# A selective-scan phase whose loop body covers one or three groups of rows, with three PSUM slots that rotate under it

## The chip, the cores and the metric

One Trainium2 (trn2) chip, one of its cores. The metric is the device time of one execution of the whole program, in microseconds (us). The program is a four-layer image network; this case is about one phase of its second layer.

## What is computed

The input is a batch of B = 16 images with 96 channels of 56 x 56 pixels (L = 3136 positions). Layer 1 holds a selective state-space scan. Cut to what matters:

```python
xs = jnp.stack([x_hw, x_wh, x_hw[..., ::-1], x_wh[..., ::-1]], axis=1)   # 4 directions, 192 channels
dts = softplus(...)                    # B, C: 16 states each
A = -jnp.exp(A_log)
def step(h, inp):
    x_t, dt_t, B_t, C_t = inp
    dA = jnp.exp(dt_t[..., None] * A)
    h = dA * h + (dt_t * x_t)[..., None] * B_t[:, :, None, :]
    return (h, jnp.einsum('bkdn,bkn->bkd', h, C_t))
_, ys = jax.lax.scan(step, h0, seq)    # over the 3136 positions
```

The other layers (a gated convolution, the rest of this block, two Fourier mixers with MLPs) are untouched by the change.

## The kernel before, in words

`scan_phase` works through T = 3B = 48 turns, one for each image b and group j of 128 rows (3b + j is the turn's number k). A turn has two directions d (0 forwards, 1 backwards along L). In each, the positions are cut into NSC = 4 chunks of SC = 784, and in each chunk there are NS = 16 states, so S = 64 steps for each direction, each a tile of 128 x 784. The kernel takes the steps in groups of four, G = 16 groups for each direction and 32 for each turn. The four steps of a group are called FIRST, BY_POOL, SECOND and THIRD.

For every step five things are done:

- TensorE replicates the row B of that state over 128 partitions with two bf16 matmuls into a PSUM slot (`replicate_b`, L1412 to L1418). `psB` has three slots of two banks each (L1287).
- u*B is formed. For FIRST, SECOND and THIRD VectorE multiplies in place in the slot (`times_b`, L1518 to L1523). For BY_POOL ScalarE copies B out of PSUM to `bsb` (`copy_b`, L1462 to L1465) and GpSimd multiplies there (L1562 to L1565); its slot then takes the decay.
- ScalarE makes the decay exp(dt*A) (`decay`, L1467 to L1477).
- VectorE scans (`scan`, L1525 to L1543): one tensor_tensor_scan of 784 positions; each adds 1 to the semaphore `h_ready`.
- GpSimd multiplies h by C (`times_c`, L1567 to L1573), where C comes by DMA into a ring of 16 tiles, and TensorE adds the products up over the states in `psY` (`add_up`, L1420 to L1431).

SyncE issues all loads (`replicate_c`, `load`); ScalarE's queue stores y.

The order of the work is written out by hand: each engine runs its own `group(k, d, g, earlier)` for all groups in turn. VectorE's group is the multiplies FIRST and SECOND, the scans FIRST and BY_POOL, the multiply THIRD, the scans SECOND and THIRD (L1545 to L1554). TensorE's (L1433 to L1447) is: wait for the slot of BY_POOL's B and fill it, add up an earlier step, fill FIRST's slot, wait for ScalarE's copy and fill SECOND's slot (the one that was copied from), add up two steps, fill THIRD's slot, add up one step.

Which slot a step has, and which earlier scan has to be done before it is filled, comes from `turn_of`, `slot` and `freed_by`:

```python
PG = 2 * G
turn_of = [g % 3 for g in range(PG - 1)] + [2]
...
return (turn_of[g % PG] + {FIRST: 0, BY_POOL: 2, SECOND: 1, THIRD: 0}[role]) % 3
```

`turn_of` gives 0, 1, 2, 0, 1, 2 and so on over the 32 groups of a turn. Since 32 is no multiple of 3, group 31 has 2 where the row would go on with 1, so that group 0 of the next turn, with 0, follows in the usual rotation. For every group but the last, `freed_by` puts TensorE's first fill after the scan BY_POOL of the group before (the value is 3), FIRST's fill after its scan SECOND (2), and ScalarE's decay into the slot after its scan THIRD (1). For group 31 the three values are 1, 3 and 2: its first fill waits for scan THIRD of group 30, FIRST's for scan BY_POOL, and ScalarE's decay for scan SECOND. In TensorE's group these are L1436 and L1439:

```python
pe.wait_ge(h_ready, freed(k, d, g, -1))
replicate_b(k, d, g, BY_POOL, slot(d * G + g, SECOND))
earlier(add_up, 5)
pe.wait_ge(h_ready, freed(k, d, g, FIRST))
```

`by_groups` (L1338 to L1357) runs turn 0 as straight code and the other 47 as a device loop, `eng.Fori(1, T)`, whose body is one turn. Each of TensorE, ScalarE, VectorE and GpSimd has its own copy of that loop; SyncE has a loop over images (L1400), whose body is three turns already. The loop's 47 passes have 46 jumps back; turn 1 is reached from turn 0 without one.

Of the kernel before, what the change touches and what calls it, by code (L numbers as in the profile page):

```python
# [12 lines left out]
ACT = mybir.ActivationFunctionType  # L13
# [26 lines left out]
def after(q):  # L40

    return q + 1 + AHEAD
# [1227 lines left out]
def scan_phase(nc, B, dt_dram, u_dram, b_dram, bc_dram, a_dram, sel_dram, w, y_dram):  # L1270


    with Phase(nc, "scan") as p:
# [33 lines left out]
        y_rows = y_dram.rearrange("b j p l -> (b j) p l")  # L1307

        G = S // 4
        PG = 2 * G  # L1310
        FIRST, BY_POOL, SECOND, THIRD = range(4)
        turn_of = [g % 3 for g in range(PG - 1)] + [2]

        def slot(g, role):

            return (turn_of[g % PG] + {FIRST: 0, BY_POOL: 2, SECOND: 1, THIRD: 0}[role]) % 3

        def freed_by(g, at):

            for back in range(0 if at == THIRD else 1, 4):  # L1320
                for role in (THIRD, SECOND, BY_POOL, FIRST):
                    if (back > 0 or role < at) and slot(g - back, role) == (slot(g, SECOND) if at == -1 else slot(g, at)):
                        return 4 * back - role
            raise AssertionError

        def freed(k, d, g, at):

            return after((2 * k + d) * S + 4 * g - freed_by(d * G + g, at))

        def multiplied(k, d, g, role):  # L1330

# [6 lines left out]
        def by_groups(eng, group, lag):  # L1338


            def turn(k):
                for d in range(2):
                    for g in range(G):
                        def earlier(step, back, d=d, g=g):
                            i = 4 * g - back
                            if i >= 0:
                                step(k, d, i)
                            elif d == 1:
                                step(k, 0, S + i)
                            elif not isinstance(k, int):  # L1350
                                step(k - 1, 1, S + i)
                        group(k, d, g, earlier)
            turn(0)
            with eng.Fori(1, T) as k:
                turn(k)
            for step in lag:
                step(T - 1, 1)  # L1357
        block = p.block()
# [47 lines left out]
        @block.tensor  # L1406
        def _(pe):
            pe.sem_inc(b_ready, AHEAD)
            pe.sem_inc(hc_used, AHEAD)
            pe.wait_ge(const, 16)  # L1410

            def replicate_b(k, d, g, role, out):  # L1412
                i = 4 * g + role
                c, n = i // NS, i % NS
                t0 = span(d, c)
                for lo, hi in parts:
                    mm = pe.matmul(psB[:, out, lo:hi], sel[d][:, n, :], brow[d][:, t0 + lo:t0 + hi], start=True, stop=True)  # L1417
                mm.then_inc(b_ready, 1)  # L1418

            def add_up(k, d, i):  # L1420
                c, n, q = i // NS, i % NS, (2 * k + d) * S + i
                t0 = span(d, c)
                if n == 0:
                    pe.wait_ge(y_copied, room((2 * k + d) * NSC + c, 1))
                    if d == 1:
                        for lo, hi in parts:
                            pe.matmul(psY[:, lo:hi], ident[:], y[:, t0 + lo:t0 + hi], start=True, stop=False)
                pe.wait_ge(hc_ready, after(q))
                for lo, hi in parts:
                    mm = pe.matmul(psY[:, lo:hi], ident[:], hc[:, i % CR, lo:hi], start=n == 0 and d == 0, stop=n == NS - 1)  # L1430
                mm.then_inc(hc_used, 1)  # L1431

            def group(k, d, g, earlier):  # L1433
                if g == 0:
                    pe.wait_ge(loaded[d], landed(k, LOADS))
                pe.wait_ge(h_ready, freed(k, d, g, -1))  # L1436
                replicate_b(k, d, g, BY_POOL, slot(d * G + g, SECOND))
                earlier(add_up, 5)
                pe.wait_ge(h_ready, freed(k, d, g, FIRST))  # L1439
                replicate_b(k, d, g, FIRST, slot(d * G + g, FIRST))  # L1440
                pe.wait_ge(bsb_ready, after(copied(k, d, g)))
                replicate_b(k, d, g, SECOND, slot(d * G + g, SECOND))
                earlier(add_up, 4)
                earlier(add_up, 3)
                pe.wait_ge(h_ready, freed(k, d, g, THIRD))
                replicate_b(k, d, g, THIRD, slot(d * G + g, THIRD))
                earlier(add_up, 2)  # L1447

            def rest(k, d):
                for i in range(S - 5, S):  # L1450
                    add_up(k, d, i)
            by_groups(pe, group, [rest])

        @block.scalar
        def _(act):
# [3 lines left out]
            for c in range(NSC):  # L1459
                act.sem_inc(stored[c], 16)  # L1460

            def copy_b(k, d, g):  # L1462
                act.wait_ge(b_ready, after(4 * copied(k, d, g)))
                act.wait_ge(h_ready, room((2 * k + d) * S + 4 * g + BY_POOL, 4))
                act.activation(bsb[:], psB[:, slot(d * G + g, SECOND), 0:SC], ACT.Copy).then_inc(bsb_ready, 1)  # L1465

            def decay(k, d, g, role):  # L1467
                i = 4 * g + role
                c, n = i // NS, i % NS
                t0 = span(d, c)  # L1470
                if role == BY_POOL:
                    act.wait_ge(h_ready, freed(k, d, g, BY_POOL))
                    out = psB[:, slot(d * G + g, BY_POOL), 0:SC]
                else:
                    act.wait_ge(h_ready, after((2 * k + d) * S + i - {FIRST: 2, SECOND: 3, THIRD: 3}[role]))
                    out = da[:, (3 * g + {FIRST: 0, SECOND: 1, THIRD: 2}[role]) % 2]
                act.activation(out, dt[d][:, t0:t0 + SC], ACT.Exp, bias=0.0, scale=at[d][:, n:n + 1]).then_inc(da_ready, 1)  # L1477
# [16 lines left out]
                act.wait_ge(y_copied, after((2 * k + 1) * NSC + c))  # L1494
                act.dma_start(y_rows[k, :, t0:t0 + SC], y[:, t0:t0 + SC]).then_inc(stored[NSC - 1 - c], 16)

            def group(k, d, g, earlier):
                if g == 0:
                    act.wait_ge(loaded[d], landed(k, LOADS))
                copy_b(k, d, g)  # L1500
                earlier(keep, 5)
                decay(k, d, g, FIRST)
                decay(k, d, g, BY_POOL)
                decay(k, d, g, SECOND)
                earlier(store, 5)
                decay(k, d, g, THIRD)

            def rest(k, d):
                keep(k, d, S - 1)
# [3 lines left out]
        @block.vector  # L1513
        def _(dve):
            dve.sem_inc(db_ready, AHEAD)
            dve.sem_inc(h_ready, AHEAD)

            def times_b(k, d, g, role):  # L1518
                i = 4 * g + role
                t0 = span(d, i // NS)  # L1520
                dve.wait_ge(b_ready, after(4 * copied(k, d, g) + {FIRST: 1, SECOND: 2, THIRD: 3}[role]))
                db = psB[:, slot(d * G + g, role), 0:SC]
                dve.tensor_tensor(db, u[d][:, t0:t0 + SC], db, ALU.mult).then_inc(db_ready, 1)  # L1523

            def scan(k, d, g, role):  # L1525
                i = 4 * g + role
                c, n, q = i // NS, i % NS, (2 * k + d) * S + i
                dve.wait_ge(da_ready, after(q))
                dve.wait_ge(hc_ready, room(q, NS))
                ps = psB[:, slot(d * G + g, role), 0:SC]  # L1530
                if role == BY_POOL:
                    dve.wait_ge(dbsb_ready, after(copied(k, d, g)))
                    decay, db = ps, bsb
                else:
                    m = multiplied(k, d, g, role)
                    dve.wait_ge(db_ready, after(m))
                    decay, db = da[:, (3 * g + {FIRST: 0, SECOND: 1, THIRD: 2}[role]) % 2], ps
                way = slice(None, None, -1) if d else slice(None)
                last = 0 if d else SC - 1
                if c > 0:  # L1540
                    dve.wait_ge(h_ready, room(q, NS))
                dve.tensor_tensor_scan(h[:, n, way], decay[:, way], db[:, way],  # L1542
                                       0.0 if c == 0 else h[:, n, last:last + 1], ALU.mult, ALU.add).then_inc(h_ready, 1)  # L1543

            def group(k, d, g, earlier):  # L1545
                if g == 0:
                    dve.wait_ge(loaded[d], landed(k, LOADS))
                times_b(k, d, g, FIRST)
                times_b(k, d, g, SECOND)
                scan(k, d, g, FIRST)  # L1550
                scan(k, d, g, BY_POOL)
                times_b(k, d, g, THIRD)
                scan(k, d, g, SECOND)
                scan(k, d, g, THIRD)  # L1554
            by_groups(dve, group, [])

        @block.gpsimd
        def _(pool):
# [13 lines left out]
                c = hc[:, i % CR]  # L1572
                pool.tensor_tensor(c, h[:, n], c, ALU.mult).then_inc(hc_ready, 1)  # L1573

            def group(k, d, g, earlier):
                if g == 0:
                    pool.wait_ge(loaded[d], landed(k, LOADS))
                times_b(k, d, g)
# [1077 lines left out]
```

## Time and profile before

| | us |
|---|---|
| time, median of 3 runs (lowest, highest) | 27289.27 (27255.41, 27307.91) |
| profiled execution, its own time | 27266.85 |
| profiled execution, span of the core | 27265.0 |
| VectorE busy | 22117.0 (81%) |
| TensorE matmul busy | 20807.1 (76%) |
| GpSimd busy | 16455.0 (60%) |
| ScalarE busy | 13770.4 (51%) |
| mean granted TensorE clock | 0.931 |

The profile is one execution of the whole program. Times of day in it count from the start of the span. The busy shares are means over all phases; the scan phase is only the part from about 6370 to 21480 us. The idle time before an instruction is put down to whatever its engine was released by. "issue" means that the profile shows nothing that the engine waited for. PEld is the load of weights, shown apart from the matmuls.

### The profile page before, as it was taken

How to read it: one execution, taken by the hardware profiler on the slowest of the kernel's cores; microseconds unless marked ns; L12 is line 12 of the kernel's file. 1: busy time of each engine (PE TensorE's matmuls, PEld its weight loads, DVE VectorE, ACT ScalarE, POOL GpSimd, SP SyncE). 2: the span in 40 equal slices, each digit the busy share in tenths (PEclk: the TensorE clock that was granted, in tenths of full speed). 3: DMA queues.
4: the chain of work that ended last, by engine and by line, in shares of the span. 5: the costliest groups of instructions: out<-in, count | busy, mean ns of one | idle time of the engine just before them, and what ended most of it. 6: DMA issues, size and time to landing. Idle time of an engine off the chain costs nothing. (4 is left out here: it accounts for less than half of the span.)

```text
span 27265.0 us, 288925 instructions
## 1 busy us (share of the span) xinstructions
PE 20807.1 (76%) x70907; PEld 10424.8 (38%) x70907; DVE 22117.0 (81%) x21752; ACT 13770.4 (51%) x17463; POOL 16455.0 (60%) x9444
## 2 busy tenths in 40 slices
PE   6888898776777777777777777777777368978888
PEld 2333343222333333333333333333333123575575
DVE  7777503888999999999999999999999763466676
ACT  4555514885444444444444444444444245545556
POOL 5666100006999999999999999999999420002003
PEclk9888999888999999999999999999999789987988
DMA  1000545778888888888888888888888893345435
GB/s 40 15 15 14 122 104 140 235 233 212 196 197 197 194 197 196 195 197 197 192 197 197 194 198 197 193 197 197 194 198 197 222 241 85 98 94 84 112 79 89
DMA packets 2000470, 4328.84 MB, mean 159 GB/s; under 512 B 654263, under 2 KB 927447, under 8 KB 1945722
## 3 DMA queue, kind: packets, MB, share of 16 engines
q1 hardware_dynamic: 1962586, 4162.02, 67.5%
q10 hardware_dynamic: 36096, 147.74, 1.7%
q8 instruction: 542, 8.88, 0.2%
q14 instruction: 1246, 10.21, 0.2%
HBM read 3507.55 MB, written 801.75 MB: 158 GB/s over the span
## 5 line engine op out<-in xcount | busy, mean ns | idle before, releaser
L1573 POOL TENSOR_TENSOR scan_c_then_hc<-scan_h,scan_c_then_hc 128x784 f32<-128x784 f32 x6144 | 11221.3, 1849 | 701.9 <-DVE scan_h L1542 697.1
L1430 PE MATMUL scan_psY<-scan_c_then_hc,scan_ident 128*128 128x512 f32 (+1 forms) x24576 | 8988.2, 498 | 0.7 <-POOL scan_c_then_hc L1573 0.7
L1477 ACT ACTIVATE scan_da<-scan_dt,scan_at 128x784 f32<-128x784 f32 x4608 | 4345.4, 943 | 3959.2 <-DVE scan_h L1542 3959.2
L1542 DVE TENSOR_TENSOR_SCAN scan_h<-scan_da,scan_h,scan_psB 128x784 f32<-128x784 f32 x3456 | 6215.9, 1823 | 0.0
L1417 PE MATMUL scan_psB<-scan_brow,scan_sel 96*128 96x512 bf16 (+1 forms) x12288 | 2906.4, 339 | 3964.9 <-DVE scan_h L1542 3613.5
L1430 PEld LDWEIGHTS scan_psY<-scan_c_then_hc,scan_ident 128*128 128x128 f32 x24576 | 4394.7, 192 | 3695.8 <-issue 3050.6
L1565 POOL TENSOR_TENSOR scan_b_then_db<-scan_u,scan_b_then_db 128x784 f32<-128x784 f32 x1536 | 2847.6, 1854 | 4005.7 <-ACT scan_b_then_db L1465 4005.7
L1523 DVE TENSOR_TENSOR scan_psB<-scan_u,scan_psB 128x784 f32<-128x784 f32 x4608 | 4263.0, 953 | 477.6 <-PE scan_psB L1417 477.5
L1417 PEld LDWEIGHTS scan_psB<-scan_brow,scan_sel 96*128 96x128 bf16 x12288 | 850.9, 99 | 6004.7 <-DVE scan_h L1542 5366.3
L1465 ACT ACTIVATE scan_b_then_db<-scan_psB 128x784 f32<-128x784 f32 x1536 | 1266.1, 824 | 2747.1 <-PE scan_psB L1417 2747.1
L2428 POOL TENSOR_TENSOR output_tiny<-output_bq 128x1 f32<-128x1 f32 x224 | 95.0, 424 | 4209.2 <-DVE output_h L2480 4209.2
L1542 DVE TENSOR_TENSOR_SCAN scan_h<-scan_psB,scan_h,scan_b_then_db 128x784 f32<-128x784 f32 x1152 | 2090.1, 1814 | 0.0
L1542 DVE TENSOR_TENSOR_SCAN scan_h<-scan_da,scan_psB 128x784 f32<-128x784 f32 x1152 | 2004.7, 1766 | 0.0
L1477 ACT ACTIVATE scan_psB<-scan_dt,scan_at 128x784 f32<-128x784 f32 x1536 | 1409.5, 918 | 1106.6 <-DVE scan_h L1542 1106.6
L701 DVE SCALAR_TENSOR_TENSOR l_psD<-l_grid,l_wdw,l_psD 128x896 f32<-128x896 f32 (+1 forms) x1280 | 1328.3, 1038 | 420.7 <-PE l_psD L465 386.5
L581 POOL TENSOR_TENSOR l_tap_sum<-l_tap_sum,l_taps 128x896 f32<-128x896 f32 (+1 forms) x640 | 1220.5, 1907 | 29.2 <-ACT l_taps L522 1.2
L465 PE MATMUL l_psD<-l_grid,l_diag 128*128 128x448 f32 x2240 | 1100.8, 639 | 154.0 <-ACT l_h L531 136.8
L570 POOL TENSOR_TENSOR l_grid<-l_up,l_dil 128x448 f32<-128x448 f32 (+1 forms) x560 | 620.5, 1108 | 987.0 <-ACT l_up L507 773.5
L1111 PE MATMUL dt_psT<-dt_raw,dt_wdt 128*128 128x448 f32 x1344 | 753.4, 710 | 470.9 <-ACT dt_raw L1131 470.4
L931 PE MATMUL conv_ps<-conv_x,conv_band 112*112 112x424 f32 (+3 forms) x2688 | 982.8, 528 | 31.7 <-DMA conv_band<-dw_pad 31.7
L465 PEld LDWEIGHTS l_psD<-l_grid,l_diag 128*128 128x128 f32 x2240 | 481.4, 225 | 775.5 <-issue 521.2
L522 ACT ACTIVATE l_taps<-l_grid,l_wdw 128x896 f32<-128x896 f32 (+1 forms) x640 | 590.2, 944 | 364.6 <-POOL l_tap_sum L581 364.1
(251 smaller groups left out, 27037.5 us busy)
## 6 DMA issues: line engine op xcount, KB each, us to landing
scan_c_then_hc<-bc_rows SPq DMA_DIRECT2D x3072, 784.0 KB, 9.0
scan_dt<-dt SPq DMA_DIRECT2D x384, 392.0 KB
scan_u<-u SPq DMA_DIRECT2D x384, 392.0 KB
dt<-dt_dt SPq DMA_DIRECT2D x96, 896.0 KB, 4.2
u<-dt_u SPq DMA_DIRECT2D x96, 896.0 KB, 5.9
spectrum_y<-first_step SPq DMA_DIRECT2D x64, 1218.0 KB
y<-scan_y ACTq DMA_DIRECT2D x192, 392.0 KB, 8.3
scan_brow<-b_rows SPq DMA_DIRECT2D x384, 147.0 KB
```

The lines of the kernel that those rows point to most:

```text
L465: mm = pe.matmul(psD[:, cc % 4, :, 0:W], diag[:, t, k], grid[:, (t + s * NT) % 2, r0:r0 + 8, k % 3:k % 3 + W], start=k == 0, stop=k == TAP ...
L581: pool.tensor_tensor(acc, acc, taps[:, n - 1, 0:8 * nc_], ALU.add).then_inc(tap_added, 1)
L701: v.scalar_tensor_tensor(a, grid[:, (t + s * NT) % 2, r0:r0 + 8 * nc_, k % 3:k % 3 + W], wdw[:, t, k:k + 1], a, ALU.mult, ALU.add).then_in ...
L931: mm = pe.matmul(out[:, :, lo:lo + n_], band[s][:, k], x[s][:, bs, lo + d:lo + d + n_], start=j == 0, stop=j == KSZ - 1)
L1417: mm = pe.matmul(psB[:, out, lo:hi], sel[d][:, n, :], brow[d][:, t0 + lo:t0 + hi], start=True, stop=True)
L1430: mm = pe.matmul(psY[:, lo:hi], ident[:], hc[:, i % CR, lo:hi], start=n == 0 and d == 0, stop=n == NS - 1)
L1465: act.activation(bsb[:], psB[:, slot(d * G + g, SECOND), 0:SC], ACT.Copy).then_inc(bsb_ready, 1)
L1477: act.activation(out, dt[d][:, t0:t0 + SC], ACT.Exp, bias=0.0, scale=at[d][:, n:n + 1]).then_inc(da_ready, 1)
L1523: dve.tensor_tensor(db, u[d][:, t0:t0 + SC], db, ALU.mult).then_inc(db_ready, 1)
L1542: dve.tensor_tensor_scan(h[:, n, way], decay[:, way], db[:, way], 0.0 if c == 0 else h[:, n, last:last + 1], ALU.mult, ALU.add).then_inc(h ...
L1565: pool.tensor_tensor(bsb[:], u[d][:, t0:t0 + SC], bsb[:], ALU.mult).then_inc(dbsb_ready, 1)
L1573: pool.tensor_tensor(c, h[:, n], c, ALU.mult).then_inc(hc_ready, 1)
```

## The change

The rotation of the slots gets a period of 96 groups, which three divides, and the loop's body becomes three turns. `w = (2 * j + d) * G + g`, with j the place of the turn in its three, numbers the groups 0 to 95. `turn_of` is gone, and so `freed_by` gives 3, 2 and 1 for every group. Turns 0 to 2 are straight code, then `eng.Fori(1, B)` runs 15 passes of three turns with k = 3b + j.

```diff
         G = S // 4
-        PG = 2 * G
+        PG = 6 * G
         FIRST, BY_POOL, SECOND, THIRD = range(4)
-        turn_of = [g % 3 for g in range(PG - 1)] + [2]
-
-        def slot(g, role):
-
-            return (turn_of[g % PG] + {FIRST: 0, BY_POOL: 2, SECOND: 1, THIRD: 0}[role]) % 3
+        assert PG % 3 == 0
+
+        def slot(w, role):
+
+            return (w + {FIRST: 0, BY_POOL: 2, SECOND: 1, THIRD: 0}[role]) % 3
...
-        def freed(k, d, g, at):
-
-            return after((2 * k + d) * S + 4 * g - freed_by(d * G + g, at))
+        def freed(k, d, g, w, at):
+
+            return after((2 * k + d) * S + 4 * g - freed_by(w, at))
...
-            def turn(k):
+            def turn(k, j):
                 for d in range(2):
                     for g in range(G):
...
-                            elif not isinstance(k, int):
+                            elif not isinstance(k, int) or k > 0:
                                 step(k - 1, 1, S + i)
-                        group(k, d, g, earlier)
-            turn(0)
-            with eng.Fori(1, T) as k:
-                turn(k)
+                        group(k, d, g, (2 * j + d) * G + g, earlier)
+            for j in range(3):
+                turn(j, j)
+            with eng.Fori(1, B) as b:
+                for j in range(3):
+                    turn(3 * b + j, j)
...
-            def group(k, d, g, earlier):
+            def group(k, d, g, w, earlier):
                 if g == 0:
                     pe.wait_ge(loaded[d], landed(k, LOADS))
-                pe.wait_ge(h_ready, freed(k, d, g, -1))
-                replicate_b(k, d, g, BY_POOL, slot(d * G + g, SECOND))
+                pe.wait_ge(h_ready, freed(k, d, g, w, -1))
+                replicate_b(k, d, g, BY_POOL, slot(w, SECOND))
                 earlier(add_up, 5)
-                pe.wait_ge(h_ready, freed(k, d, g, FIRST))
-                replicate_b(k, d, g, FIRST, slot(d * G + g, FIRST))
+                pe.wait_ge(h_ready, freed(k, d, g, w, FIRST))
+                replicate_b(k, d, g, FIRST, slot(w, FIRST))
```

The remaining hunks hand w through the helpers of the other engines in the same way. Within a turn no instruction changes its place. What changes is what stands between one turn and the next. On TensorE, before the change, this is the end of the loop's body, with the last fill and the last adding up of group 31 (`scan_psB` is the three slots, `scan_psY` the sums), followed by the jump to the body's first row:

```order
L1445 REGISTER_ALU
L1417 MATMUL scan_psB<-scan_brow,scan_sel 128x512
L1417 MATMUL scan_psB<-scan_brow,scan_sel 128x272
L1428 REGISTER_ALU
L1430 MATMUL scan_psY<-scan_c_then_hc,scan_ident 128x512
L1430 MATMUL scan_psY<-scan_c_then_hc,scan_ident 128x272
L1354 REGISTER_ALU
L1354 COMPARE_AND_BRANCH
```

The body's first rows, to which it jumps, and which turn 0 reaches straight:

```order
L1354 ISA
L1436 ISA
L1417 MATMUL scan_psB<-scan_brow,scan_sel 128x512
L1417 MATMUL scan_psB<-scan_brow,scan_sel 128x272
L1428 ISA
L1430 MATMUL scan_psY<-scan_c_then_hc,scan_ident 128x512
```

After the change, on TensorE, the same edge of two turns inside the body (lines are those of the changed kernel, two higher):

```order
L1447 REGISTER_ALU
L1419 MATMUL scan_psB<-scan_brow,scan_sel 128x512
L1419 MATMUL scan_psB<-scan_brow,scan_sel 128x272
L1432 MATMUL scan_psY<-scan_c_then_hc,scan_ident 128x512
L1432 MATMUL scan_psY<-scan_c_then_hc,scan_ident 128x272
L1437 ISA
L1438 ISA
L1419 MATMUL scan_psB<-scan_brow,scan_sel 128x512
L1419 MATMUL scan_psB<-scan_brow,scan_sel 128x272
L1430 REGISTER_ALU
L1432 MATMUL scan_psY<-scan_c_then_hc,scan_ident 128x512
L1432 MATMUL scan_psY<-scan_c_then_hc,scan_ident 128x272
```

The branch is gone from it, and two rows of register work (ISA) remain. TensorE's loop body grows from 697 to 2082 such rows; the count of register rows for each turn stays the same to within three. The jump back stands at the end of every third turn.

## Rows read from the trace of the kernel before

**Rows 1.** The page: head line, and busy time with instructions of each engine.

```profile
span 27265.0 us, 288925 instructions
PE 20807.1 (76%) x70907; PEld 10424.8 (38%) x70907; DVE 22117.0 (81%) x21752; ACT 13770.4 (51%) x17463; POOL 16455.0 (60%) x9444
```

**Rows 2.** Windows (length, busy by engine, granted clock, DMA share, GB/s): phase; 31 groups.

```profile
6370.00:21480.00 15110.00, 11219.75 (x37615) 5374.50 (x37616) 14658.65 (x10750) 7181.27 (x8060) 13932.14 (x7677) 0.98 0.88 196
...
12661.90:12961.00 299.10, 223.94 (x761) 107.31 (x760) 295.76 (x217) 145.13 (x164) 280.95 (x155) 1.00 0.91 201
```

**Rows 3.** Source L1523, VectorE's multiplies: what they sat idle for, us, times.

```profile
  PE scan_psB L1417: 477.5, 95
```

**Rows 4.** VectorE's timeline, group 30 of turn 19 to group 0 of turn 20.

```profile
12632.78 1.82 DVE L1523 TENSOR_TENSOR scan_psB<-scan_u,scan_psB 128x784 f32<-128x784 f32 x2
...
12638.89 3.56 DVE L1542 TENSOR_TENSOR_SCAN scan_h<-scan_da,scan_h,scan_psB 128x784 f32<-128x784 f32 x2
12646.65 1.86 DVE L1523 TENSOR_TENSOR scan_psB<-scan_u,scan_psB 128x784 f32<-128x784 f32 x2 [4.20 <-PE scan_psB L1417]
...
12652.78 3.58 DVE L1542 TENSOR_TENSOR_SCAN scan_h<-scan_da,scan_h,scan_psB 128x784 f32<-128x784 f32 x2
12661.90 1.86 DVE L1523 TENSOR_TENSOR scan_psB<-scan_u,scan_psB 128x784 f32<-128x784 f32 x2 [5.54 <-PE scan_psB L1417]
```

**Rows 5.** TensorE's timeline over the same two places.

```profile
12642.51 0.84 PE L1417 MATMUL scan_psB<-scan_brow,scan_sel 96*128 96x512 bf16 x2 [4.27 <-DVE scan_h L1542]
...
12650.66 1.48 PE L1430 MATMUL scan_psY<-scan_c_then_hc,scan_ident 128*128 128x512 f32 x4
12658.01 0.83 PE L1417 MATMUL scan_psB<-scan_brow,scan_sel 96*128 96x512 bf16 x2 [5.87 <-issue]
...
12661.24 0.94 PE L1417 MATMUL scan_psB<-scan_brow,scan_sel 96*128 96x512 bf16 x4
```

**Rows 6.** VectorE's timeline: phase start; first stalls of both kinds; last ones.

```profile
6367.74 2.06 DVE L1523 TENSOR_TENSOR scan_psB<-scan_u,scan_psB 128x784 f32<-128x784 f32 x2 [26.14 <-PE scan_psB L1417]
...
6667.45 1.86 DVE L1523 TENSOR_TENSOR scan_psB<-scan_u,scan_psB 128x784 f32<-128x784 f32 x2 [3.75 <-PE scan_psB L1417]
...
6992.37 1.86 DVE L1523 TENSOR_TENSOR scan_psB<-scan_u,scan_psB 128x784 f32<-128x784 f32 x2 [5.65 <-PE scan_psB L1417]
...
21172.53 1.86 DVE L1523 TENSOR_TENSOR scan_psB<-scan_u,scan_psB 128x784 f32<-128x784 f32 x2 [5.70 <-PE scan_psB L1417]
...
21471.97 1.86 DVE L1523 TENSOR_TENSOR scan_psB<-scan_u,scan_psB 128x784 f32<-128x784 f32 x2 [3.68 <-PE scan_psB L1417]
```

**Rows 7.** VectorE's timeline, from turn 0 into turn 1, without a jump.

```profile
6673.58 3.58 DVE L1542 TENSOR_TENSOR_SCAN scan_h<-scan_da,scan_h,scan_psB 128x784 f32<-128x784 f32 x2
6677.08 1.83 DVE L1523 TENSOR_TENSOR scan_psB<-scan_u,scan_psB 128x784 f32<-128x784 f32 x2
```

**Rows 8.** TensorE's timeline at the same place.

```profile
6671.46 1.48 PE L1430 MATMUL scan_psY<-scan_c_then_hc,scan_ident 128*128 128x512 f32 x4
6672.86 0.51 PE L1417 MATMUL scan_psB<-scan_brow,scan_sel 96*128 96x512 bf16 x2
...
6675.48 0.84 PE L1417 MATMUL scan_psB<-scan_brow,scan_sel 96*128 96x512 bf16 x4 [0.79 <-DVE scan_h L1542]
```

**Rows 9.** Windows of TensorE (length, busy, granted clock, DMA share, GB/s): jump, break.

```profile
12652.30:12658.00 5.70, 0.00 (x0) 0.71 0.51 99
12642.51:12650.30 7.79, 7.73 (x18) 0.66 0.34 83
```

**Rows 10.** DMA queues in the window 12652:12658 (packets, MB, share).

```profile
q14 instruction: 3, 0.02, 2.6%
q8 instruction: 1, 0.02, 1.5%
```

**Rows 11.** The page: instruction queues over the whole span.

```profile
q8 instruction: 542, 8.88, 0.2%
q14 instruction: 1246, 10.21, 0.2%
```

More of the change, by code:

```diff
@@ L1309, in scan_phase, with freed_by @@
         G = S // 4
-        PG = 2 * G
+        PG = 6 * G
         FIRST, BY_POOL, SECOND, THIRD = range(4)
-        turn_of = [g % 3 for g in range(PG - 1)] + [2]
-        def slot(g, role):
-            return (turn_of[g % PG] + {FIRST: 0, BY_POOL: 2, SECOND: 1, THIRD: 0}[role]) % 3
-        def freed_by(g, at):
+        assert PG % 3 == 0
+        def slot(w, role):
+            return (w + {FIRST: 0, BY_POOL: 2, SECOND: 1, THIRD: 0}[role]) % 3
+        def freed_by(w, at):
             for back in range(0 if at == THIRD else 1, 4):
                 for role in (THIRD, SECOND, BY_POOL, FIRST):
-                    if (back > 0 or role < at) and slot(g - back, role) == (slot(g, SECOND) if at == -1 else slot(g, at)):
+                    if (back > 0 or role < at) and slot(w - back, role) == (slot(w, SECOND) if at == -1 else slot(w, at)):
                         return 4 * back - role
             raise AssertionError
-        def freed(k, d, g, at):
-            return after((2 * k + d) * S + 4 * g - freed_by(d * G + g, at))
+        def freed(k, d, g, w, at):
+            return after((2 * k + d) * S + 4 * g - freed_by(w, at))
         def multiplied(k, d, g, role):
@@ L1431, in add_up @@
                 mm.then_inc(hc_used, 1)
-            def group(k, d, g, earlier):
+            def group(k, d, g, w, earlier):
                 if g == 0:
                     pe.wait_ge(loaded[d], landed(k, LOADS))
-                pe.wait_ge(h_ready, freed(k, d, g, -1))
-                replicate_b(k, d, g, BY_POOL, slot(d * G + g, SECOND))
+                pe.wait_ge(h_ready, freed(k, d, g, w, -1))
+                replicate_b(k, d, g, BY_POOL, slot(w, SECOND))
                 earlier(add_up, 5)
-                pe.wait_ge(h_ready, freed(k, d, g, FIRST))
-                replicate_b(k, d, g, FIRST, slot(d * G + g, FIRST))
+                pe.wait_ge(h_ready, freed(k, d, g, w, FIRST))
+                replicate_b(k, d, g, FIRST, slot(w, FIRST))
                 pe.wait_ge(bsb_ready, after(copied(k, d, g)))
-                replicate_b(k, d, g, SECOND, slot(d * G + g, SECOND))
+                replicate_b(k, d, g, SECOND, slot(w, SECOND))
                 earlier(add_up, 4)
                 earlier(add_up, 3)
-                pe.wait_ge(h_ready, freed(k, d, g, THIRD))
-                replicate_b(k, d, g, THIRD, slot(d * G + g, THIRD))
+                pe.wait_ge(h_ready, freed(k, d, g, w, THIRD))
+                replicate_b(k, d, g, THIRD, slot(w, THIRD))
                 earlier(add_up, 2)
@@ L1460, in _, with copy_b, decay @@
                 act.sem_inc(stored[c], 16)
-            def copy_b(k, d, g):
+            def copy_b(k, d, g, w):
                 act.wait_ge(b_ready, after(4 * copied(k, d, g)))
                 act.wait_ge(h_ready, room((2 * k + d) * S + 4 * g + BY_POOL, 4))
-                act.activation(bsb[:], psB[:, slot(d * G + g, SECOND), 0:SC], ACT.Copy).then_inc(bsb_ready, 1)
-            def decay(k, d, g, role):
+                act.activation(bsb[:], psB[:, slot(w, SECOND), 0:SC], ACT.Copy).then_inc(bsb_ready, 1)
+            def decay(k, d, g, w, role):
                 i = 4 * g + role
@@ L1471, in decay @@
                 if role == BY_POOL:
-                    act.wait_ge(h_ready, freed(k, d, g, BY_POOL))
-                    out = psB[:, slot(d * G + g, BY_POOL), 0:SC]
+                    act.wait_ge(h_ready, freed(k, d, g, w, BY_POOL))
+                    out = psB[:, slot(w, BY_POOL), 0:SC]
                 else:
@@ L1495, in store, with group @@
                 act.dma_start(y_rows[k, :, t0:t0 + SC], y[:, t0:t0 + SC]).then_inc(stored[NSC - 1 - c], 16)
-            def group(k, d, g, earlier):
+            def group(k, d, g, w, earlier):
                 if g == 0:
                     act.wait_ge(loaded[d], landed(k, LOADS))
-                copy_b(k, d, g)
+                copy_b(k, d, g, w)
                 earlier(keep, 5)
-                decay(k, d, g, FIRST)
-                decay(k, d, g, BY_POOL)
-                decay(k, d, g, SECOND)
+                decay(k, d, g, w, FIRST)
+                decay(k, d, g, w, BY_POOL)
+                decay(k, d, g, w, SECOND)
                 earlier(store, 5)
-                decay(k, d, g, THIRD)
+                decay(k, d, g, w, THIRD)
             def rest(k, d):
@@ L1516, in _, with times_b @@
             dve.sem_inc(h_ready, AHEAD)
-            def times_b(k, d, g, role):
+            def times_b(k, d, g, w, role):
                 i = 4 * g + role
@@ L1521, in times_b, with scan @@
                 dve.wait_ge(b_ready, after(4 * copied(k, d, g) + {FIRST: 1, SECOND: 2, THIRD: 3}[role]))
-                db = psB[:, slot(d * G + g, role), 0:SC]
+                db = psB[:, slot(w, role), 0:SC]
                 dve.tensor_tensor(db, u[d][:, t0:t0 + SC], db, ALU.mult).then_inc(db_ready, 1)
-            def scan(k, d, g, role):
+            def scan(k, d, g, w, role):
                 i = 4 * g + role
@@ L1529, in scan @@
                 dve.wait_ge(hc_ready, room(q, NS))
-                ps = psB[:, slot(d * G + g, role), 0:SC]
+                ps = psB[:, slot(w, role), 0:SC]
                 if role == BY_POOL:
@@ L1543, in scan, with group @@
                                        0.0 if c == 0 else h[:, n, last:last + 1], ALU.mult, ALU.add).then_inc(h_ready, 1)
-            def group(k, d, g, earlier):
+            def group(k, d, g, w, earlier):
                 if g == 0:
                     dve.wait_ge(loaded[d], landed(k, LOADS))
[L1548 to L1554, printed above, removed]
+                times_b(k, d, g, w, FIRST)
+                times_b(k, d, g, w, SECOND)
+                scan(k, d, g, w, FIRST)
+                scan(k, d, g, w, BY_POOL)
+                times_b(k, d, g, w, THIRD)
+                scan(k, d, g, w, SECOND)
+                scan(k, d, g, w, THIRD)
             by_groups(dve, group, [])
@@ L1573, in times_c, with group @@
                 pool.tensor_tensor(c, h[:, n], c, ALU.mult).then_inc(hc_ready, 1)
-            def group(k, d, g, earlier):
+            def group(k, d, g, w, earlier):
                 if g == 0:
```

## Prediction

> **What bounds the kernel.** I began with the page's head: VectorE is busy for 81% of the span, more than any other engine [rows 1]. That is a mean over all phases, so I cut the scan phase out with a view of windows: between 6370 and 21480 us VectorE is busy for 14,658.65 of 15,110 us, 97% [rows 2]. So VectorE sets this phase, GpSimd is next with 13,932 us (92%), and a gain can come only from VectorE's idle time or from shorter work on it. The change shortens no instruction, so the next view was what VectorE idles for. All of it stands before the multiplies u*B, behind TensorE's fills of the PSUM slots: 477.5 us in 95 waits [rows 3].
>
> 95 is 1 + 48 + 46. VectorE's timeline shows the three kinds. One wait of 26.14 us opens the phase (first loads) [rows 6]. The other 94 come in pairs at the end of each turn. The first of a pair is before group 31, 4.20 us in turn 19; the second before group 0 of the next turn, 5.54 us [rows 4]. Turn 0 has only the first: it passes into turn 1 with no idle time before the multiplies at 6677.08 [rows 7]. Turn 47 has nothing after it. So there are 48 waits of the first kind, from 3.75 us in turn 0 to 3.68 in turn 47, and 46 of the second, from 5.65 to 5.70 us [rows 6]. Adding up each kind's rows of that timeline over all turns I get 183.9 us (3.13 to 4.20, mean 3.83) and 267.4 us (5.07 to 6.70, mean 5.81). With the 26.14 that is 477.5, the total of [rows 3].
>
> **What each kind is.** TensorE's timeline tells them apart. Before group 31 TensorE idles 4.27 us until a scan of VectorE ends, and fills at 12642.51 [rows 5], just after VectorE's last pair of scans of group 30 (12638.89 + 3.56 = 12642.45) [rows 4]. That is the break in the rotation: the first fill of group 31 waits for scan THIRD of group 30 instead of scan BY_POOL, and VectorE then has nothing left to do until the fill, ScalarE's copy and the next fills are through, 4.1 us later. Before group 0 TensorE's gap is 5.87 us and its releaser is "issue" [rows 5]: all it needed was there, and VectorE's scans had been running since 12652.78 [rows 4]. The edge from turn 0 to turn 1 has the same waits and register rows but no jump; there the first fill follows TensorE's last matmuls without a gap (6671.46 + 1.48 = 6672.94 against 6672.86), and the next fills end at 6676.32, 0.76 us before VectorE wants them [rows 7, 8]. So the second wait is the jump back of the loop. The Trainium skill, "Runtime: NRT & Kernel Launch", section "Instruction fetch mechanics", says that a taken branch whose target has not been prefetched waits for a fetch by DMA. By that rule the trace agrees: four instruction packets land in these 6 us [rows 10].
>
> **The change part by part.**
>
> 1. *The break goes.* 48 waits, 183.9 us, all on VectorE's path. Behind them nothing else is late: in the other 31 groups of a turn VectorE has no idle time, with the same three release values that group 31 gets. The cover is thin: TensorE's fills are 0.76 us early [rows 7, 8]; ScalarE's and GpSimd's parts hang on the same fills. Bounds: 0 (if group 31 stays late for another reason) and 48 x 4.20 = 202 us. I take 183.9, since group 31 becomes one like the others.
> 2. *Jumps.* There are 47 edges between turns. Before, one is straight and 46 are jumps. After, edges 0-1 and 1-2 are straight code, 2-3 falls into the loop, each of 15 passes has two edges inside (30), and 14 are jumps. 32 jumps go: 32 x 5.81 = 185.9 us. What remains is 14 x 5.81 = 81 us.
> 3. *Edges inside the body.* They keep two register rows on TensorE. The edge of turns 0 and 1 has them too and costs VectorE nothing [rows 7]. Bounds: 0 and the price of a jump. I take 0. The spacing of group 31 and group 0 there is 9.63 us (6677.08 - 6667.45) [rows 6, 7]; at a jump it is 15.25 - 5.54 = 9.71 with the idle time taken off [rows 4], so 32 x 0.08 = 2.6 us more come back.
> 4. *The price of a remaining jump.* Its target is now three turns back instead of one. Below, 5.07 us, the cheapest jump now; above, 11.6 us, twice the mean, if a farther target costs another fetch. I take 5.81, since no turn boundary inside straight code shows anything that depends on length. Without the break ahead of it TensorE reaches the jump less cooled: after a break it had run at a granted 0.66 [rows 9]. I count nothing for that; it can only help, by tenths of a us.
> 5. *Covers.* The stalls were also the time in which others caught up. In 31 groups without a stall (299.1 us) GpSimd is busy 280.95, the DMA queues 0.91 of the time [rows 2]. Neither fills the time, and neither made VectorE wait once, so the faster turn costs nothing there. Beyond the scan phase nothing changes.
>
> Sum: 183.9 + 185.9 + 2.6 = 372.4 us. The profiled execution would go from 27266.85 to 26894.5 us. It lies 22.4 us under the median of the three runs, 27289.27, and from that the forecast is 26917 us, 1.36% less.
>
> **The rivals.**
>
> *Only the break is worth something (26917 + 188 = 27105 us).* The edge of two turns itself costs VectorE 5.8 us, by its register work and semaphore values, and not the jump. Then 46 edges stay as they are and 183.9 us are saved. Against it is the edge 0-1, which has these rows and no idle time; for it, that it is one example, and that turn 0 waits on constants. There is a rule of the chip that gives the same time. The Trainium skill, "Advanced Engine Details and Errata", section "Control Flow Timing", prices a compare-and-branch at about 108 ns; by it 32 jumps fewer would be an estimated 3.5 us. The 5.87 us of [rows 5] speak against that for this loop.
>
> *The jump's price grows with the body (27082 us).* Three times the body, three times 5.81: 14 x 17.4 = 244 us stay of 267, and 183.9 + 23 = 207 us are saved. Nothing in the profile speaks for a price by length; the jumps now spread only by 1.6 us.
>
> *Slower: the body has to be fetched anew before the loop goes on.* The place is TensorE's jump at the end of every third turn. The instruction queues moved 19.09 MB for 288,925 instructions, 66 bytes each [rows 1, 11]. TensorE's 31 groups show 761 matmuls and 760 loads of weights [rows 2]; for 32 groups and with 181 register, wait and branch rows this is about 1,750 instructions for a turn, 5,250 for three, 347 KB. In the gap 0.04 MB came in 6 us [rows 10], 6.7 GB/s; at that rate the body takes 52 us, and 14 of them 728 us, against 451.3 us that all 94 waits cost now: 277 us slower, 27566 us. It decides from 32.2 us for each jump. Against it: one turn would then have cost 17 us, and 5.9 were seen. In the Trainium skill, the section on instruction fetch named above gives TensorE room for 2048 instructions, so by that page one turn would fit and three would not; nothing in this trace shows that limit.
>
> *The change doesn't do what it says.* If a break were left somewhere in the 96 groups, one wait of 3.8 us would stay in some turns, 61 us at one for each three. But 96 is a multiple of 3, and all engines take their slot from the same w.
>
> **How the numbers follow.** Forecast as above: 0.84. Only the break: 0.06, of it 0.01 for a jump that is cheap in itself, as the page has it. Price by length: 0.05. Fetched anew: 0.03. Something between these: 0.02. The predicted time is that of the first case, 26917 us. Its own bounds are 14 x (5.07 - 5.81) = -10 us, 14 x 5.8 = +81 us for a doubled jump, and the runs' own spread of about 26 us to either side; the first case alone holds over 8 in 10, so the range is 26875 to 27000 us. A measurement of this kernel can tell about 0.2%, 55 us, from no change. The first three cases are all faster than that: 0.95. Within 0.2%: 0.02, a jump at about 32 us. Slower: 0.03.
>
> **What would show it.** VectorE's waits before its multiplies should be 15 instead of 95, 26 us at the start and 14 of 5 to 7 us, 107 us in all. They should lie 3 turns, about 922 us, apart, with no wait before group 31. A turn without a jump should take 305.4 us, and the phase 14,740 us. TensorE's gaps by "issue" of 6 us should be 14. I am wrong if there are idle times at edges inside the body (first rival), if 14 jumps show far more than 7 us (second and third), or if the waits vanish as said and the phase does not shrink, because GpSimd or the DMA queues then made VectorE wait.

## The result

| | us |
|---|---|
| before, median of 3 (lowest, highest) | 27289.27 (27255.41, 27307.91) |
| changed, median of 3 (lowest, highest) | 26864.93 (26846.46, 26881.86) |
| changed, profiled execution (span) | 26881.86 (26879.7) |
| forecast (range) | 26917 (26875 to 27000) |

The ratio is 0.9846, with a 95% interval from 0.9824 to 0.9868: 424 us faster by the medians, 385 by the two profiled executions. The forecast was 372 us, and the measured time lies 10 us under the range. A second measurement of the same two kernels on one chip (below) gave 26867.64 against 27293.63 us.

The page of the changed kernel, head, busy times and instruction queues:

```profile
span 26879.7 us, 286990 instructions
PE 20669.3 (77%) x70907; PEld 10366.1 (39%) x70907; DVE 22108.9 (82%) x21752; ACT 13782.1 (51%) x17463; POOL 16451.4 (61%) x9444
...
q8 instruction: 462, 7.57, 0.1%
q14 instruction: 1034, 8.47, 0.1%
```

The number of matmuls and of VectorE's instructions is the same as in [rows 1], and VectorE's busy time is the same to 8 us; so what the phase lost is time between its instructions. The source view of VectorE's multiplies, what they sat idle for (us, times), answers to [rows 3]:

```profile
  PE scan_psB L1419: 79.7, 15
```

95 waits have become 15, as forecast, but they hold 79.7 us and not 107. One is the start of the phase, 26.2 us. The other 14 hold 53.5 us, 3.82 each (2.60 to 4.52), where 5.81 was forecast. The phase took 15110.4 us from VectorE's first multiply to the start of its last pair of scans; now it takes 14704.5. That is 405.9 us less. The parts of the program outside the phase differ by 21 us between the two profiles, in the other direction. They vary by themselves: over the twelve profiled executions of this study, the time less the phase lies between 12119 and 12197 us. A difference of some tens of us between two kernels is therefore read from the phase.

VectorE's timeline at an edge of two turns inside the body, and at a jump back:

```profile
9434.64 3.67 DVE L1544 TENSOR_TENSOR_SCAN scan_h<-scan_da,scan_h,scan_psB 128x784 f32<-128x784 f32 x2
9438.13 1.93 DVE L1525 TENSOR_TENSOR scan_psB<-scan_u,scan_psB 128x784 f32<-128x784 f32 x2
...
10045.01 3.84 DVE L1544 TENSOR_TENSOR_SCAN scan_h<-scan_da,scan_h,scan_psB 128x784 f32<-128x784 f32 x2
10053.06 1.86 DVE L1525 TENSOR_TENSOR scan_psB<-scan_u,scan_psB 128x784 f32<-128x784 f32 x2 [4.22 <-PE scan_psB L1419]
```

The edge inside the body shows no idle time; the multiplies follow 3.49 us after the scans' start, as from turn 0 to turn 1 before (3.50) [rows 7]. At the jump they follow 8.05 us after it, so this jump costs 4.56 us by the starts. The idle time of 4.22 is less, because it counts from the end of the record, and this one is longer (3.84 us) than in the rows of before (3.58). By the starts the 46 jumps before cost 5.90 us each, and the 14 now 4.19. TensorE's timeline at the same two places:

```profile
9434.01 0.51 PE L1419 MATMUL scan_psB<-scan_brow,scan_sel 96*128 96x512 bf16 x2
...
9436.63 0.84 PE L1419 MATMUL scan_psB<-scan_brow,scan_sel 96*128 96x512 bf16 x4 [0.80 <-DVE scan_h L1544]
...
10043.15 1.48 PE L1432 MATMUL scan_psY<-scan_c_then_hc,scan_ident 128*128 128x512 f32 x4
10048.92 0.83 PE L1419 MATMUL scan_psB<-scan_brow,scan_sel 96*128 96x512 bf16 x2 [4.30 <-DVE scan_h L1544]
```

The gap at the jump is 4.30 us, against 5.87 in [rows 5]. That it is put down to a scan of VectorE is chance: the pair of scans happened to end at 10048.85. Of the 14 gaps five are labelled so and nine "issue", they all measure 3.69 to 4.60 us, and they end anywhere from 0.53 us before the end of these scans to 0.38 after it.

So the two large parts went as forecast, and something made each jump that remained cheaper, by 2.0 us of idle time or 1.7 us by the starts. The question for the experiments was what.

### The profile page after: what moved, and what is told of

Same layout as the page of the kernel before. It is cut to its first block and busy times, and to the rows that moved or that the text cites. A ratio compares the mean times of both kernels' runs of the same rounds, so it can differ in the third digit from the quotient of the medians.

```text
span 26879.7 us, 286990 instructions
## 1 busy us (share of the span) xinstructions
PE 20669.3 (77%) x70907; PEld 10366.1 (39%) x70907; DVE 22108.9 (82%) x21752; ACT 13782.1 (51%) x17463; POOL 16451.4 (61%) x9444
## 5 line engine op out<-in xcount | busy, mean ns | idle before, releaser
L1432 PE MATMUL scan_psY<-scan_c_then_hc,scan_ident 128*128 128x512 f32 (+1 forms) x24576 | 8873.5, 493 | 0.7 <-POOL scan_c_then_hc L1575 0.7
L1544 DVE TENSOR_TENSOR_SCAN scan_h<-scan_da,scan_h,scan_psB 128x784 f32<-128x784 f32 x3456 | 6603.7, 1992 | 0.0
L1419 PE MATMUL scan_psB<-scan_brow,scan_sel 96*128 96x512 bf16 (+1 forms) x12288 | 2849.6, 334 | 3714.3 <-DVE scan_h L1544 3604.9
L1525 DVE TENSOR_TENSOR scan_psB<-scan_u,scan_psB 128x784 f32<-128x784 f32 x4608 | 4754.4, 1113 | 79.9 <-PE scan_psB L1419 79.7
L1544 DVE TENSOR_TENSOR_SCAN scan_h<-scan_psB,scan_h,scan_b_then_db 128x784 f32<-128x784 f32 x1152 | 2283.6, 1982 | 0.0
L1544 DVE TENSOR_TENSOR_SCAN scan_h<-scan_da,scan_psB 128x784 f32<-128x784 f32 x1152 | 2114.4, 1908 | 0.0
```

## The experiments

In all of them "before" is the kernel before on the same chip, run beside it.

**1. The longer body with the break kept.**

```diff
-            return (w + {FIRST: 0, BY_POOL: 2, SECOND: 1, THIRD: 0}[role]) % 3
+            return (turn_of[w % (2 * G)] + {FIRST: 0, BY_POOL: 2, SECOND: 1, THIRD: 0}[role]) % 3
```

with `turn_of` as before, on the changed kernel.

> Three turns in the loop's body as in the change, but the slots rotate as before, with the break at group 31 of every turn. 48 breaks and 14 jumps. Theory A (neighbour): a jump costs VectorE 5.8 us of idle time when a break stands just ahead of it and 3.8 us when none does. Then the 14 jumps show 5.8 us each, and the time is 32 x 5.9 = 189 us under the kernel before. Theory B (place of the code): the jump became cheaper because the longer body puts its first instructions elsewhere in the fetched code. Then the 14 jumps show 3.8 us each, and the time is 189 + 23 = 212 us under before. Both: 48 breaks of 3.1 to 4.2 us.

Measured: 27096.5 us against 27293.63, ratio 0.9938 (0.9921 to 0.9955), 197 us less. The time alone lies between the two theories; the phase is 186.6 us shorter than before, where Theory A had 189 and B 212, and the timeline decides. The 14 jumps show 5.15 to 6.53 us, mean 5.89, and the 48 breaks 3.10 to 4.20, mean 3.86. The source view of the multiplies:

```profile
  PE scan_psB L1419: 293.0, 63
```

With the same length of code and nearly the same place of it as in the changed kernel, a jump is dear again. Theory A holds, B falls.

**2. The short body with the break moved away from the jump.**

```diff
-        turn_of = [g % 3 for g in range(PG - 1)] + [2]
+        turn_of = [(g + (g >= 15)) % 3 for g in range(PG)]
```

> The kernel before with the break in the rotation at group 15 of each turn instead of group 31: 48 breaks, 46 jumps, the same code length. Theory A (neighbour): the jumps show 3.8 us instead of 5.8, and the time is 46 x 1.7 = 77 us under the kernel before. Theory B (place of the code): the jumps stay at 5.8 us and the time does not change. Both: the breaks keep 3.1 to 4.2 us.

Measured: 27197.27 us, ratio 0.9969 (0.9956 to 0.9982), 96 us less; the phase is 78.3 us shorter. The 46 jumps show 2.73 to 4.85 us, mean 3.95; the 48 breaks 3.98. The source view:

```profile
  PE scan_psB L1417: 398.7, 95
```

Theory A again. The one line changes no loop, no count of VectorE's waits and one recorded instruction in each pass (288,878 for 288,925). By the starts the jumps cost 84.9 us less together and the breaks 8.8 us more: the jump's price depends on what stands ahead of it.

**3. No jump at all.** On the changed kernel, 24 turns ahead of the loop and 24 in its body, which then runs once:

```diff
-            for j in range(3):
+            for j in range(24):
                 turn(j, j)
-            with eng.Fori(1, B) as b:
-                for j in range(3):
-                    turn(3 * b + j, j)
+            with eng.Fori(1, T // 24) as b:
+                for j in range(24):
+                    turn(24 * b + j, j)
```

> The change with 24 turns in the body and 24 ahead of it: every edge of two turns is straight code, no jump back is left. If what remains in the changed kernel is the jump alone, VectorE waits for the slots once (26 us at the start) and not 15 times, and the time is 14 x 4.2 = 59 us under the changed kernel. If edges cost something by themselves, or if eight times the code costs fetches, there are waits at edges and the time is not lower.

Measured: 26818.61 us (26792.53 to 26826.46), ratio 0.9835 (0.9818 to 0.9851). One wait is left, and the phase takes 14649.1 us, 55 less than in the changed kernel:

```profile
  PE scan_psB L1419: 26.2, 1
```

It is the fastest kernel of this study, 49 us under the changed one on the same chip; the four times of each do not overlap.

**4. The changed kernel again.**

> The changed kernel once more. By the two profiles the change is worth 385 us, by the medians of three runs 424. If the 39 us between them are spread of the runs, this one falls between 360 and 430 us under the kernel before.

Measured: 26867.64 us (26855.15 to 26896.39), ratio 0.9855 (0.9839 to 0.9872), 426 us less. Its 14 jumps show 3.65 to 4.43 us, mean 4.03, and its phase 14707.3 us. The phase repeats within 3 us; the 385 us of the two first profiles were low because of what lies outside the phase.

**5, 6. Almost no C traffic.** Of each C load only the first 49 of 784 positions are brought, so what these kernels leave out is 15 of 16 parts of the C rows. One full load fills the ring ahead of the loop, by which the wait at the phase's start grows from 26 to 39 or 40 us:

```diff
-src = bc_dram[b, d, kk, NS + n:NS + n + CG, t0:t0 + SC].rearrange("(o n) l -> o n l", o=1).to_broadcast([64, CG, SC])
-sp.dma_start(hc[64 * half:64 * half + 64, g * CG % CR:g * CG % CR + CG], src).then_inc(c_loaded[g % RINGS], 16)
+src = bc_dram[b, d, kk, NS + n:NS + n + CG, t0:t0 + 49].rearrange("(o n) l -> o n l", o=1).to_broadcast([64, CG, 49])
+sp.dma_start(hc[64 * half:64 * half + 64, g * CG % CR:g * CG % CR + CG, 0:49], src).then_inc(c_loaded[g % RINGS], 16)
```

> The kernel before, but each DMA of C rows brings only the first 49 of 784 positions (all DMAs, waits and counts stay; C is wrong in the rest, from one full load ahead of the loop). This takes away most of the data traffic that can stand in the way of instruction fetches. Why is a jump dearer just behind a break? Theory C (traffic): the break shifts the C rows' transfer into the jump's fetch. Then the 46 jumps, 5.8 us in the kernel before, fall to 4 us or less. Theory D (lead): after a break TensorE's sequencer has no lead, whatever the DMA queues do. Then they stay at 5.8 us. Breaks: 3 to 4.2 us by both.

> The changed kernel with the same small C loads. Theory C (traffic): the 14 jumps, now 3.8 us, come to the same value as in the kernel before with small loads, within 0.3 us. Theory D (lead): they stay near 3.8 us, and 2 us under that kernel's.

Each kernel was run once. Measured on the kernel before: 27086.4 us against 27295.04, 46 jumps of 0.24 to 2.18 us, mean 1.34, and 48 breaks still of 3.79. On the changed kernel: 26788.19 us, 13 jumps with a wait, mean 1.42, the fourteenth without; its phase is 35 us shorter than the changed kernel's. The two values of a jump are equal within 0.1 us. Theory C holds and D falls: the break makes the jump dearer only through the data traffic, and most of a jump's price is traffic too.

What one sees of it in the gap itself: windows over TensorE's gap at a jump (length, busy, granted clock, DMA share, GB/s), kernel before with the break just ahead:

```profile
6982.50:6988.49 5.99, 0.00 (x0) 0.72 0.51 99
```

the changed kernel:

```profile
10044.62:10048.92 4.30, 0.01 (x1) 0.79 0.30 58
```

and the kernel before with small C loads:

```profile
6999.26:7001.74 2.48, 0.01 (x1) 1.00 0.03 10
```

Over all such gaps of each kernel (46, 14 and 46) the means are: gap 6.03 us with the DMA queues busy for 3.08 of it; 4.13 with 1.20; 2.41 with 0.08. The kernel with the break at group 15 has 4.31 with 1.27. The DMA view cuts a gap in 40 slices. Kernel before (each slice 0.15 us):

```profile
GB/s 230 168 251 230 126 272 188 209 209 147 251 188 209 230 147 230 168 243 152 110 0 0 0 0 0 0 0 0 0 0 0 0 0 0 0 0 0 0 0 0
```

Changed kernel (each 0.11 us):

```profile
GB/s 321 117 292 58 263 204 175 292 58 269 29 0 153 0 0 0 0 76 0 0 0 0 0 0 0 0 0 0 0 0 0 0 0 0 0 0 0 0 0 0
```

In both a transfer of C rows is in flight when the gap opens, and the gap ends about 3 us after that transfer has drained, 20 slices of 0.15 us in the one, 29 of 0.11 us in the other (the two single values there, 153 and 76, are instruction packets in an otherwise empty stretch). Behind a break just ahead of the jump twice as much is left to drain.

The packet that TensorE waits for can be picked out. At each jump one packet of 16 KB comes on the instruction queue q8, which experiments 7 and 8 show to be TensorE's. On average it starts 2.89 us after the gap opens in the kernel before, and 1.10 us after in the changed kernel, in both some 0.3 us before the last C packet ends. With small C loads in the kernel before, it starts 0.51 us before the gap opens. And TensorE goes on 1.55 to 1.97 us after the end of this packet at each of the 300 jumps of the ten kernels that have jumps on TensorE. So the gap is the time until this packet gets through, its own 1.1 to 1.5 us, and then 1.6 to 2.0 us. What the data traffic changes is when the packet starts.

**7, 8. Whose jump it is.** `by_groups` got a parameter for the number of turns in the body, so that one engine can have 24 and the others three:

```diff
-            by_groups(pe, group, [rest])
+            by_groups(pe, group, [rest], 24)
```

> The changed kernel, with 24 turns in the body for TensorE alone (no jump left on it); ScalarE, VectorE and GpSimd keep three and their 14 jumps. If TensorE's jump alone makes VectorE wait, only the start's wait of 26 us is left and the time is that of the kernel with 24 turns on all engines, 26818 us. If the other engines' jumps are nearly as late, 14 waits of 1 to 3 us stay, on VectorE's own jump or on ScalarE's.

> The reverse: TensorE keeps the body of three turns and its 14 jumps, the other three engines have 24. If TensorE's jump is the whole price, 14 waits of 3.8 us and 26865 us, as in the changed kernel. If the four engines' fetches at one moment hold each other up, the waits fall by 1 us or more.

Measured with TensorE alone freed of jumps: 26839.62 us (26831.98 to 26854.64), ratio 0.9831 (0.9814 to 0.9847), phase 14656.2 us. Its source view:

```profile
  PE scan_psB L1419: 28.3, 9
  issue: 2.0, 3
```

Without the start's 25.4 us, 4.9 us in 11 waits are left. The time is 21 us over the 26818 that was expected; the phase is only 7 us longer than with 24 turns on all four. With the three others freed and TensorE's 14 jumps kept: 26868.43 us (26866.51 to 26905.62), ratio 0.9841 (0.9824 to 0.9857), phase 14708.5 us, 14 waits of 4.11 us, as in the changed kernel (4.19 us by the starts in both). TensorE's jump is the price; those of VectorE, ScalarE and GpSimd hide but for those 5 to 7 us, and their fetches do not make TensorE's longer by anything that shows.

The page of the kernel with TensorE alone freed tells the two instruction queues apart:

```profile
q14 instruction: 1034, 8.47, 0.1%
q8 instruction: 392, 6.42, 0.1%
```

q14 has as many packets as in the changed kernel, q8 70 fewer; with the three others freed it is q8 that keeps its 462, and q14 falls to 740. So q8 brings TensorE's instructions and q14 those of the others.

**9, 10. Four breaks, and the break three groups ahead of the jump.**

```diff
-        turn_of = [g % 3 for g in range(PG - 1)] + [2]
+        turn_of = [(g + (g + 1) // 8) % 3 for g in range(PG)]
```

and, for the second, `(g + (g >= 28)) % 3`.

> The kernel before with four breaks in a turn (groups 7, 15, 23 and 31) instead of one: 192 breaks, 46 jumps. If a break costs VectorE 3.9 us wherever it stands, 144 more cost 562 us, and the time is 27,855 us; the jumps stay at 5.8 us, since a break still stands just ahead of each. If part of the 3.9 us is taken back elsewhere, the time rises by clearly less.

> The kernel before with the break at group 28 instead of 31, three groups ahead of the jump. If a break makes the jump dear by moving the C rows' transfer into the fetch, its effect lasts only as long as that transfer is out of its usual place: a few groups on, the ring of 16 C tiles has filled up again and the jumps cost 3.9 us as with the break at group 15. If they still show over 5 us, the shift outlives three groups.

Each was run once, and so was the kernel before beside them. Measured with four breaks: 27889.82 us against 27320.49, 569 us more, where 562 were expected. The source view:

```profile
  PE scan_psB L1417: 1062.5, 239
```

239 is 1 + 192 + 46, and the jumps stay at 5.9. The phase is 600.5 us longer than in the profile of before, so nothing of a break's price is given back elsewhere: by the starts the 144 added breaks cost 4.12 us each. With the break at group 28: 27179.69 us against 27320.49, jumps of 3.92 us, breaks of 3.87. Three groups are enough for the transfers to be back in their usual place.

## Why the prediction was right or wrong

*What bounds the phase, and the count of waits*: right. VectorE was the bound, and its idle time was all there was to gain. The 95 waits became 15, and with 24 turns in the body one.

*Part 1, the break, 183.9 us*: right. No wait is left before group 31, and experiment 9 shows nearly the same price, 4.12 us by the starts, for each of 144 added breaks. By the starts the 48 breaks cost 187.4 us, 3.90 each, since a record covers some 0.07 us of the next instruction's time; the prediction had allowed for this at the jumps (its 2.6 us) and not here, so the term is 3.5 us too small.

*Part 2, 32 jumps of 5.81 us*: right as to what those 32 jumps cost in the kernel before. Edges inside the body are free (part 3), as turn 0 had shown, and with them the first rival fell.

*Part 4, the price of a remaining jump, 81 us for 14*: this is the step that failed. "I take 5.81", between 5.07 and 11.6, and I looked only for reasons that would make it dearer, by length. It measured 3.82 us (4.19 in starts against 5.90): 14 x 1.71 = 24 us. The lower bound, "the cheapest jump now", was taken among jumps that all had a break just ahead. The price of a jump and the price of the break were not independent: the break moved the transfer of C rows into the jump's fetch, whose packet began 2.9 us into the gap and begins 1.1 us into it now. In the sum the coupling should have stood with the break. Taking it away also saves 1.7 us at each jump that stays, and by experiment 2 this is worth 46 x 1.85 = 85 us in the kernel before.

I did name a neighbour effect in part 4, the granted clock after a break (0.66), and gave it some tenths. The clock was not it: no matmul runs in the gap, which is where the 1.7 us went, and in experiment 5 the breaks stay, with the granted clock behind them as before (0.74 on average in both, from 4.1 us before group 31's multiplies to 3.7 us after), only the traffic goes, and a jump costs 1.34 us.

*Part 5, covers*: right that nothing else made VectorE wait, though its row was misread. The window of 299.1 us [rows 2] ends 3.4 us inside the stall before group 31. The 31 groups take 295.7 us, of which GpSimd is busy 279.2, 94%; the cover was thinner than it looked, and it held.

*The sum*: by terms as they measured, by the starts, 187.4 for the breaks, 271.3 - 58.7 = 212.6 for the jumps, 400.0 us together. The phase is 405.9 us shorter; of the other 6, 2 lie inside groups 31 and 0, just behind the stalls, and 4 are spread over the other groups. From 405.9 to the medians' 424 us it is 18 us, within the spread of single runs (the thirteen runs of before beside experiments 1 to 4 lie between 27241.84 and 27369.73). So of the 52 us between forecast and result the remaining jumps are 24, the breaks 3.5, 6 lie elsewhere in the phase, and 18 outside it, where nothing was changed. With the 24 us of the jumps in the sum the forecast would have been 26893 us, 28 us above the median; its range, moved with it, would have been 26851 to 26976 and would have held the result.

*The rivals*: 14 jumps of 3.8 us rule out a price that grows with the body and the whole fetch anew of 52 us. With the queues nearly idle TensorE's gap at a jump was still 2.41 us. The Trainium skill, "Advanced Engine Details and Errata", section "Control Flow Timing", has 108 ns for a compare-and-branch; as the price of this loop's jump the measurement decides against that figure. The gap follows the traffic on the DMA queues, 6.03, 4.13 and 2.41 us for 3.08, 1.20 and 0.08 us of it. The Trainium skill, "Runtime: NRT & Kernel Launch", section "Instruction fetch mechanics", says that a taken branch can wait for a fetch by DMA; the trace agrees, with the 16 KB packet on q8 at each jump.

What stays open: why a break leaves twice as much of the transfer in flight at the jump. That it is a matter of the phase between the release of the C tiles and the jump fits experiments 2 and 10, but the release itself was not shifted alone.

## What to carry to other kernels

Two stalls that stand next to each other in a trace may be coupled; before one is priced as what remains when the other goes, look at what the first does to the second, here to the DMA traffic in its gap. Here a loop's jump back cost a fetch of instructions, it counted on one engine alone, and the fetch waited for data in flight. In a loop like this one, lengthen the body of that engine (experiment 7), or put the jump where the queues are quiet (experiments 2 and 10 moved the break instead, with that effect). A stall that comes once in so many units, in a table with a period that does not divide, can be moved for nothing by one line before it is removed by a larger change.

## What was not expected of the hardware

In some executions VectorE's records grow while it runs without a stall. In the changed kernel's profile, late in the first stretch of six turns without a jump and just after it:

```profile
8204.41 1.52 DVE L1525 TENSOR_TENSOR scan_psB<-scan_u,scan_psB 128x784 f32<-128x784 f32 x1
8205.27 4.14 DVE L1544 TENSOR_TENSOR_SCAN scan_h<-scan_da,scan_h,scan_psB 128x784 f32<-128x784 f32 x2
8213.73 1.86 DVE L1525 TENSOR_TENSOR scan_psB<-scan_u,scan_psB 128x784 f32<-128x784 f32 x2 [4.31 <-PE scan_psB L1419]
```

A multiply that takes 0.96 us after a stall is recorded with 1.52, and a pair of scans of 3.58 with 4.14, while the starts stay apart as before (0.87 and 3.49 us). The records overlap more; the work is no slower. It is not a matter of the kernel alone. In the second profile of the same kernel (experiment 4) the multiply has grown to 1.17 us at the same place. With 24 turns in all bodies (experiment 3) it reaches 1.41 us, but falls back several times with no stall. In experiments 6, 7 and 8 it stays at about 0.95 us through stretches just as long. Why stays open. The idle time in front of a stall shrinks by what the record has grown: the 14 jumps have 3.82 us of it in the first profile, 4.03 in the second and 4.11 in experiment 8, and 4.19, 4.24 and 4.19 by the starts. For a price read starts, not idle or busy time.

Jumps also go with more bytes fetched: with 32 fewer jumps on each of four engines the two instruction queues moved 16.04 MB and not 19.09 [rows 11], for nearly as many executed instructions (286,990 and 288,925). The breaks have no part in it: the kernel of experiment 1 moved 16.04 MB too, that of experiment 2 19.09.
